# A softmax divided after its values, and weights split by GpSimd, in a gated attention and FFN block on one core

## The chip, the cores and the metric

One core of a Trainium2 chip runs the whole program. The time is device microseconds of one execution. Engines: TensorE (PE in the profile), VectorE (DVE), ScalarE (ACT), GpSimd (POOL), and SyncE (SP), which issues most transfers.

## The reference

Sixteen sequences of 128 tokens with 512 channels. Each goes through an attention block whose keys and values come from a context of 128 channels, and then through an FFN of width 2048.

```python
x = x + tanh(g_xattn) * attention(layernorm(x), ctx_512, ctx_512, q_norm_w, k_norm_w, w_out)
x = x + tanh(g_ffn) * ffn(layernorm(x), W0, bias0, W1, bias1)
# attention: rms norm of q and k, 16 heads of 32 channels on 4 kv heads, rope on q and k,
# softmax(scores / sqrt(32), causal) @ v, then @ w_out.T
# ffn: float16(float16(gelu(float16(x) @ W0.T + bias0)) @ W1.T + bias1)
```

## The kernel before

A sequence fills the 128 partitions. Attention of sequence `s` runs in steps: moments and normalising (VectorE, the inverse root on GpSimd), `rope` (GpSimd), transposes of queries and keys and `scores` (TensorE), `mask_and_max` (VectorE, 16 heads), `exponentials` (ScalarE, 16 heads, with the row sums as a second output), `invert` (VectorE, 8 sums at a time), `scale_probs` (GpSimd, four groups of four heads), `transpose_probs` (TensorE), `copy_probs` from PSUM, `apply_values`, `copy_mixed`, `project`, `add_residual`, and the moments of the second norm.

Sequences 0 to 4 (`EARLY` = 5) run with no FFN work beside them. After them the FFN's products are laid between the attention steps, in places: eight places to a sequence, counted from 0 over all sequences, so `PLACES * 6 + 2` is place 2 of sequence 6. The FFN takes four sequences as one group of 512 tokens, with 16 units of W0 and 16 quarter units of W1. The order on each engine is written out by hand, and every engine runs its own list in order; semaphores join them. A unit of W0 is 8 matmuls of 512 columns (four chunks, a high and a low half).

Each weight chunk is split into a high half in fp32r and the rest (`w_split`): a cast and a subtraction. The W0 chunks 0 to 7 are cast by ScalarE and subtracted by VectorE during sequences 0 to 3 and at sequence 5; chunks 8 to 15 while the units of sequence 5 run. The split W0 is stored and fetched again (`w0_ring`) for the later groups. W1 is loaded into the room of W0 once a chunk's unit is done and its copy is stored; GpSimd casts it and VectorE subtracts (`split_w1`), mostly in sequence 6. In the early sequences `keep_busy` gives TensorE products that nobody reads.

Before a unit's activation on ScalarE comes a wait for `widen` (VectorE, fp16 to fp32r) of three units before, because `hidden16` has three slots.

Of the kernel before, what the change touches and what calls it, by code (L numbers as in the profile page):

```python
# [7 lines left out]
P = 128  # L8
SEQS = 16
D = 512  # L10
# [22 lines left out]

PLACES = 8
# [50 lines left out]
def scaled_before(s):  # L85

    return GROUPS * s - (2 if s > TILES else 0)


def sums_apart(s):  # L90

    return (2, 3) if s < SEQS and first_unit(PLACES * s + 2) else ()

# [6 lines left out]
def build(nc, x, ctx, g_xattn, g_ffn, q_norm_w, k_norm_w, w_out_t, w0_t, bias0_in, w1_t, bias1_in, cos_in, sin_in, out):  # L100
    stack = ExitStack()
    with stack:
# [26 lines left out]
        ident16 = sb("ident16", [P, P], FP16)  # L129
        w_out = sb("w_out", [P, PER_GROUP, D])  # L130
# [39 lines left out]
        ps_x = [bank[:, :].bitcast(FP16)[:, 0:D].rearrange("p (k t) -> p k t", k=KC) for bank in (ps_mixed, ps_proj)]  # L170
# [12 lines left out]
        warm_made = sem("warm_made")  # L183
        const_zeroed = sem("const_zeroed")
# [22 lines left out]
        scaled_by_dve = sem("scaled_by_dve")  # L207
# [12 lines left out]
        x_copied = sem("x_copied")  # L220
        w0_hi_done = sem("w0_hi_done")
        w0_split = sem("w0_split")
        w1_hi_done = sem("w1_hi_done")
# [8 lines left out]
        def x_bank(j):  # L232

            return ps_x[j % 2 if j >= TILES else 1 if j < TILES - 1 else 0]
# [7 lines left out]
        def _(sp):  # L242
# [10 lines left out]
            def store_w0(f):  # L253
                sp.wait_ge(w0_split, f + 1)
                sp.dma_start(w0_split_out[f, :, :], w_split[:, f, :].bitcast(FP32)).then_inc(w0_stored[f], 16)
# [70 lines left out]
        def _(pool):  # L326
# [14 lines left out]
            def rope(s):  # L341
# [12 lines left out]
                if s > EARLY:  # L354
# [3 lines left out]
            def scale_probs(s, g):  # L358
                pool.wait_ge(inverted, 2 * s + g // 2 + 1)
# [3 lines left out]

            def cast_w1(c):
                pool.wait_ge(w1_landed[c], 16)
                nc.gpsimd.tensor_copy(w_split[:, c, 0:D], w_raw[:, c, D:2 * D]).then_inc(w1_hi_done, 1)
# [5 lines left out]
            nc.gpsimd.memset(mixed_t[:, :], 0.0).then_inc(warm_made, 1)  # L372
            pool.wait_ge(const_zeroed, 3)
# [14 lines left out]
            for s in range(SEQS + 1):  # L388
                if s + 1 < SEQS:
                    rope(s + 1)  # L390
                if s > EARLY + 1:
                    for c in W1_CASTS.get(s, ()):
                        cast_w1(c)
# [3 lines left out]
                if s == TILES:  # L397
                    x2_inverse_root(s - 1)
                if s + 2 < SEQS:
                    inverse_root(s + 2)  # L400
                if s > TILES and s % TILES == 0:
                    x2_inverse_root(s - 1)
                if s < SEQS and s != TILES:
# [9 lines left out]
        def _(act):  # L413
# [9 lines left out]
            def copy_probs(s, g):  # L423
                bank = ps_ffn[g % 2] if s < EARLY else ps_scores[g]
                act.wait_ge(probs_transposed, GROUPS * s + g + 1)

                after(act, values_applied, s)
                nc.scalar.activation(probs_t[:, g, :], bank[:, :], ACT.Copy).then_inc(probs_copied[g], 1)  # L428
# [12 lines left out]
            def cast_w0(f):  # L441
                act.wait_ge(w0_raw_landed[f], 16)
                nc.scalar.activation(w_split[:, f, 0:D], w_raw[:, f, D:2 * D], ACT.Copy)\
                    .then_inc(w0_hi_done, 1)

# [33 lines left out]
            for f in W0_CASTS[-1]:  # L479
                cast_w0(f)  # L480
            copy_queries(0)
            for s in range(EARLY):
                if s:
                    copy_probs(s - 1, 2)
                    copy_probs(s - 1, 3)
                if s >= 3:
                    copy_x(s - 3)
                exponentials(s, (0, 1, 2, 3))
                copy_queries(s + 1)
                for f in W0_CASTS.get(s, ()):  # L490
                    cast_w0(f)
                copy_probs(s, 0)
                copy_probs(s, 1)
            copy_probs(EARLY - 1, 2)
            copy_probs(EARLY - 1, 3)
            copy_x(TILES - 2)
            copy_x(TILES - 1)
            for s in range(EARLY, SEQS + 1):
                place = PLACES * s
                if s > EARLY:  # L500
                    if s < SEQS:
                        copy_queries(s)
                    copy_probs(s - 1, 0)
                    copy_probs(s - 1, 2)
# [3 lines left out]
                if s < SEQS:  # L508
# [6 lines left out]
                for p in range(1, PLACES):  # L515
                    activate(place + p)
                    if s == EARLY:
                        cast_w0(SPLIT_EARLY + p)
                    for j, behind in x_transposes(s):
# [6 lines left out]
        def _(dve):  # L526
# [51 lines left out]
            def invert(s, half):  # L578
# [6 lines left out]
                if s == EARLY:  # L585
                    dve.wait_ge(scaled_by_dve, 2)
                nc.vector.reciprocal(inv_sum[:, heads], prob_sum[:, heads]).then_inc(inverted, 1)  # L587

            def copy_probs(s, g):
                bank = ps_ffn[g % 2] if s < EARLY else ps_scores[g]  # L590
# [3 lines left out]
                nc.vector.tensor_copy(probs_t[:, g, :], bank[:, :]).then_inc(probs_copied[g], 1)  # L594
# [5 lines left out]
            def scale_probs(s, g):  # L600
                dve.wait_ge(inverted, 2 * s + g // 2 + 1)
                rows = probs_of(s)[:, g * D:(g + 1) * D].rearrange("p (n k) -> p n k", k=P)
                nc.vector.tensor_tensor(rows, rows, inv_sum[:, g * PER_GROUP:(g + 1) * PER_GROUP].unsqueeze(2)
# [392 lines left out]
```

## Time and profile before

| | |
|---|---|
| Time, median of 3 runs | 423.58 us (421.5 to 423.93) |
| Profiled execution, its own time | 422.77 us |
| Its span | 421.0 us |
| TensorE busy | 396.5 us (94%) |
| VectorE, ScalarE, GpSimd busy | 256.0, 215.6, 171.4 us |
| Mean granted TensorE clock | 0.984 |

The busy share of TensorE counts matmuls whose ends are modelled, and those of `keep_busy` too. The granted clock has two levels here, 1.00 (2.4 GHz) and 0.50 (1.2 GHz); a figure between them for a stretch is a mix of the two. A start time is counted from the start of the span.

### The profile page before, as it was taken

How to read it: one execution, taken by the hardware profiler on the slowest of the kernel's cores; microseconds unless marked ns; L12 is line 12 of the kernel's file. 1: busy time of each engine (PE TensorE's matmuls, PEld its weight loads, DVE VectorE, ACT ScalarE, POOL GpSimd, SP SyncE). 2: the span in 40 equal slices, each digit the busy share in tenths (PEclk: the TensorE clock that was granted, in tenths of full speed). 3: DMA queues.
4: the chain of work that ended last, by engine and by line, in shares of the span. 5: the costliest groups of instructions: out<-in, count | busy, mean ns of one | idle time of the engine just before them, and what ended most of it. 6: DMA issues, size and time to landing. Idle time of an engine off the chain costs nothing.

```text
span 421.0 us, 7026 instructions
## 1 busy us (share of the span) xinstructions
PE 396.5 (94%) x2244; PEld 283.9 (67%) x2244; DVE 256.0 (61%) x959; ACT 215.6 (51%) x665; POOL 171.4 (41%) x178
## 2 busy tenths in 40 slices
PE   8389998999959999999999999999999999999995
PEld 3355556575745777768586777768686767888884
DVE  5898888998898475483947274583845232322121
ACT  2788887968535153574957162675856101333000
POOL 4668883734949345180817254170803100000000
PEclk9799999999997999999999999999999999999999
DMA  6994000499710120437380110246370000683001
GB/s 175 336 370 148 2 3 0 145 366 414 271 50 2 37 77 25 129 129 232 112 269 22 56 59 26 76 144 218 132 255 2 25 26 25 225 292 108 26 25 50
DMA packets 28212, 53.51 MB, mean 127 GB/s; under 512 B 3088, under 2 KB 13456, under 8 KB 28048
## 3 DMA queue, kind: packets, MB, share of 16 engines
q1 hardware_dynamic: 27456, 52.97, 37.3%
q8 instruction: 18, 0.29, 0.3%
q10 hardware_dynamic: 720, 0.10, 0.1%
q14 instruction: 18, 0.15, 0.1%
HBM read 40.48 MB, written 12.58 MB: 126 GB/s over the span
## 4 chain that ended last, share of the span: by engine, by line
PE 65%; ACT 11%; DVE 9%; POOL 8%; issue 5%; DMA 2%; SPq 0%; POOLq 0%; DVEq 0%; ACTq 0%
PE bank L912 29%; PE bank L895 21%; PE bank L858 6%; ACT probs L438 4%; PE bank L812 4%; ACT L468 2%; POOL probs_odd L361 2%; ACT probs L435 2%; PE bank L846 2%; PE bank L830 2%; DVE w_split L641 2%; DMA ctx_ring<-in_ctx 2%; POOL probs L361 2%; DVE probs L564 1%; ACT hidden L464 1%
## 5 line engine op out<-in xcount | busy, mean ns | idle before, releaser
L912 PE MATMUL bank<-w_split,hidden 128*128 128x512 f32 x512 | 130.1, 407 | 0.0
L912 PEld LDWEIGHTS bank<-w_split,hidden 128*128 128x128 f32 x512 | 95.2, 190 | 29.5 <-issue 8.7
L895 PE MATMUL bank<-x_t,w_ring 128*128 128x512 f32 x384 | 93.2, 398 | 0.3
L895 PEld LDWEIGHTS bank<-x_t,w_ring 128*128 128x128 f32 x384 | 71.1, 188 | 21.6 <-issue 5.3
L438 ACT ACTIVATE probs<-probs,minus_max 128x128 f32<-128x128 f32 x176 | 67.9, 388 | 21.0 <-DVE minus_max L564 21.0
L464 ACT ACTIVATE hidden<-bank,bias 128x512 f16<-128x512 f32 x64 | 43.9, 686 | 63.3 <-PE bank L895 58.5
L361 POOL TENSOR_TENSOR probs<-probs,inv_sum 128x512 f32<-128x512 f32 x54 | 61.5, 1159 | 29.8 <-DVE inv_sum L587 29.8
L858 PE MATMUL bank<-w_out,mixed_t 128*128 128x512 f32 x128 | 58.5, 599 | 4.3 <-DVE mixed_t L610 4.2
L656 DVE CAST hidden<-hidden 128x512 fp32r<-128x512 f16 x64 | 32.6, 516 | 49.0 <-ACT hidden L464 49.0
L349 POOL TENSOR_TENSOR qk_cos<-qk_normed,rope_cos 128x640 f32<-128x640 f32 x15 | 23.3, 1556 | 93.5 <-DVE qk_normed L553 93.5
L564 DVE CUSTOM_DVE_ANT_0 probs<-bank,causal 128x128 f32<-128x128 f32 x224 | 49.2, 285 | 9.5 <-PE bank L830 9.5
L666 DVE TENSOR_TENSOR ffn<-bank,bias 128x512 f16<-128x512 f32 x16 | 11.1, 691 | 61.9 <-PE bank L912 61.9
L858 PEld LDWEIGHTS bank<-w_out,mixed_t 128*128 128x128 f32 x128 | 23.5, 189 | 33.7 <-issue 23.0
L451 ACT ACTIVATE x_t<-bank 128x512 fp32r<-128x512 f16 x16 | 9.4, 597 | 53.1 <-PE bank L870 53.1
L895 PE MATMUL bank<-x_t,w_split 128*128 128x512 f32 x128 | 31.7, 400 | 1.6 <-ACT x_t L451 1.2
L438 ACT ACTIVATION_READ_ACCUMULATOR probs<-probs,minus_max 128x1 f32 x176 | 33.1, 188 | 0.0
L895 PEld LDWEIGHTS bank<-x_t,w_split 128*128 128x128 f32 x128 | 23.5, 188 | 10.3 <-issue 2.2
L428 ACT ACTIVATE probs_t<-bank 128x512 f32<-128x512 f32 x42 | 24.4, 600 | 9.8 <-PE bank L812 9.7
L812 PE MATMUL bank<-ident,probs 128*128 128x128 f32 x224 | 28.8, 278 | 0.1
L812 PEld LDWEIGHTS bank<-ident,probs 128*128 128x128 f32 x224 | 25.9, 143 | 1.4 <-POOL probs L361 0.5
L352 POOL TENSOR_TENSOR qk_sin<-qk_normed,rope_sin 128x320 f32<-128x320 f32 x30 | 25.5, 872 | 0.0
L830 PE MATMUL bank<-k_t,q_t 32*128 32x128 f32 x512 | 19.9, 294 | 5.9 <-DVE probs_t L594 5.1
(74 smaller groups left out, 459.4 us busy)
## 6 DMA issues: line engine op xcount, KB each, us to landing
w_ring<-w_split_out SPq DMA_DIRECT2D x48, 512.0 KB, 4.2
w_raw<-in_w_t SPq DMA_DIRECT2D x32, 256.0 KB, 6.5
w_split_out<-w_split SPq DMA_DIRECT2D x16, 512.0 KB, 7.5
x_ring<-in_x SPq DMA_DIRECT2D x16, 256.0 KB, 3.4
out<-x_ring SPq DMA_DIRECT2D x16, 256.0 KB, 2.0
ctx_ring<-in_ctx SPq DMA_DIRECT2D x16, 64.0 KB, 3.4
w_out<-in_w_out_t SPq DMA_DIRECT2D x1, 1024.0 KB, 8.3
norm_w<-in_q_norm_w SPq DMA_DIRECT2D x1, 256.0 KB, 3.4
```

Source lines behind the costliest of these rows:

```text
L352: nc.gpsimd.tensor_tensor(turned[:, :, h, :], halves[:, :, 1 - h, :], table[:, :, h, :], ALU.mult)\
L361: nc.gpsimd.tensor_tensor(rows, rows, inv_sum[:, g * PER_GROUP:(g + 1) * PER_GROUP].unsqueeze(2) .to_broadcast([P, PER_GROUP, P]), ALU.mul ...
L428: nc.scalar.activation(probs_t[:, g, :], bank[:, :], ACT.Copy).then_inc(probs_copied[g], 1)
L438: nc.scalar.activation(row, row, ACT.Exp, bias=minus_max[:, h:h + 1], scale=-1.0, accum_out=prob_sum[:, h:h + 1]).then_inc(exped, 1)
L464: nc.scalar.activation(hidden16[:, n % H16_RING, :], ps_ffn[f % 2][:, :], ACT.Gelu, bias=bias0[:, f:f + 1]).then_inc(hidden_rounded, 1)
L564: nc.vector.tensor_tensor_reduce(out=probs_of(s)[:, h * P:(h + 1) * P], in0=ps_scores[g][:, n * P:(n + 1) * P], in1=causal[:, :], scale=-1 ...
L656: nc.vector.tensor_copy(hidden[:, f, :], hidden16[:, n % H16_RING, :]).then_inc(hidden_ready, 1)
L812: last = nc.tensor.transpose(bank[:, n * P:(n + 1) * P], probs_of(s)[:, h * P:(h + 1) * P], ident[:, :])
L830: last = nc.tensor.matmul(ps_scores[g][:, cols], q_t[rows, cols], k_t[rows, :], start=True, stop=True)
L858: last = nc.tensor.matmul(ps_proj[:, :], mixed_t[:, n * P:(n + 1) * P], w_out[:, n, :], start=(n == 0), stop=(n == PER_GROUP - 1))
L895: last = nc.tensor.matmul(ps_ffn[f % 2][:, :], halves[:, cols], x_t[:, k, :], start=(k == 0 and half == 0), stop=(k == KC - 1 and half == 1))
L912: last = nc.tensor.matmul(ps_ffn[t % 2][:, :], hidden[:, f, t * P:(t + 1) * P], w_split[:, f, half * D:(half + 1) * D], start=(f == 0 and ...
```

## The change

In sequences 0 to 4 the exponentials are no longer divided before their transposes. TensorE multiplies the transposed exponentials by a block of ones (`add_exponentials`), which leaves each head's sum in all 32 rows of the head; VectorE takes the reciprocal of that 128x512 bank (`invert_sums`) and multiplies the mixed values by it in two halves (`scale_mixed`), in the place of `copy_mixed`. The two `invert` and four `scale_probs` of each early sequence, and the accumulated row sums, go away. GpSimd takes both steps of the split of W0 chunks 0 to 7 and the last addition of `rope` from sequence 2 on. All `keep_busy` inside the loop go; ten stand ahead of it. The rows of `x` and `ctx` are loaded ahead of the stores of W0, and the W1 chunks ahead of the first four fetches of the ring. GpSimd casts W1 chunks 0 to 7 and subtracts 6 and 7, ScalarE casts 8 to 15, VectorE subtracts the other 14, and ScalarE makes all four `copy_probs` through sequence 6. The transposes of the normed rows for the FFN use the FFN's banks and are placed later. Numbers of sequences in `scaled_before`, semaphore names and waits follow.

```diff
-W0_CASTS = {-1: range(0, 2), 0: range(2, 5), 1: range(5, 6), 2: range(6, 7), 3: range(7, 8)}
-W0_SUBS = {0: range(0, 5), 5: range(5, 8)}
-W1_CASTS = {5: range(0, 4), 6: range(4, 12), 7: range(12, 16)}
-W1_SUBS_BEHIND = {PLACES * 6 + 2: range(0, 2), PLACES * 6 + 3: range(2, 4), PLACES * 6 + 4: range(4, 6),
-                  PLACES * 6 + 5: range(6, 9), PLACES * 6 + 6: range(9, 12), PLACES * 7 + 1: range(12, 16)}
+W0_SPLITS = {0: (0, 1), 1: (2, 3), 2: (4, 5), 3: (6,), 4: (7,)}
+W1_POOL = 8
+W1_CASTS = {5: range(0, 6), 6: range(6, W1_POOL)}
+W1_POOL_SUBS = range(6, W1_POOL)
+W1_ACT_CASTS = {PLACES * 6 + 4: (8,), PLACES * 6 + 5: (9,), PLACES * 6 + 6: (10,), PLACES * 6 + 7: (11,)}
+W1_SUBS_BEHIND = {PLACES * 6 + 2: (0, 1), PLACES * 6 + 3: (2,), PLACES * 6 + 4: (3,), PLACES * 6 + 5: (4,),
+                  PLACES * 6 + 6: (5,), PLACES * 7: (8, 9), PLACES * 7 + 1: range(10, 16)}
...
+def copied_by_act(s):
+    return (0, 1, 2, 3) if s < EARLY + 2 else (0, 2)
...
             load(5)
-            for f in range(5):
-                store_w0(f)
             for f in range(12, FC):
                 load_w0(f)
-            for f in range(5, SPLIT_EARLY):
-                load(f + 1)
+            for s in range(6, X_RING):
+                load(s)
+            for f in range(SPLIT_EARLY):
                 store_w0(f)
-            load(9)
-            for f in range(W0_RING):
-                fetch_w0(1, f)
             for c in range(FC):
                 if SPLIT_EARLY + c < FC:
                     store_w0(SPLIT_EARLY + c)
                 load_w1(c)
+            for f in range(W0_RING):
+                fetch_w0(1, f)
...
-                if s > EARLY:
+                if s > 1:
                     pool.wait_ge(rope_products, 3 * s)
                     nc.gpsimd.tensor_tensor(qk_cos[:, :], qk_cos[:, :], qk_sin[:, :], ALU.add).then_inc(roped, 1)
...
+            def split_w0(f):
+                pool.wait_ge(w0_raw_landed[f], 16)
+                nc.gpsimd.tensor_copy(w_split[:, f, 0:D], w_raw[:, f, D:2 * D]).then_inc(w0_hi_early, 1)
+                pool.wait_ge(w0_hi_early, f + 1)
+                nc.gpsimd.tensor_tensor(w_split[:, f, D:2 * D], w_raw[:, f, D:2 * D],
+                                        w_split[:, f, 0:D].bitcast(FP32), ALU.subtract).then_inc(w0_split_early, 1)
...
+            for s in range(EARLY):
+                rope(s + 1)
+                for f in W0_SPLITS[s][:1] if s < TILES else ():
+                    split_w0(f)
+                inverse_root(s + 2)
+                for f in W0_SPLITS[s][1:]:
+                    split_w0(f)
+                if s:
+                    x2_inverse_root(s - 1)
+            for f in W0_SPLITS[TILES]:
+                split_w0(f)
+            for s in range(EARLY, SEQS + 1):
                 if s + 1 < SEQS:
                     rope(s + 1)
-                if s > EARLY + 1:
-                    for c in W1_CASTS.get(s, ()):
...
-                    if h // PER_GROUP in sums_apart(s):
+                    if s < EARLY or h // PER_GROUP in sums_apart(s):
...
-            for f in W0_CASTS[-1]:
-                cast_w0(f)
             copy_queries(0)
             for s in range(EARLY):
-                if s:
-                    copy_probs(s - 1, 2)
-                    copy_probs(s - 1, 3)
+                exponentials(s, (0, 1, 2, 3))
                 if s >= 3:
                     copy_x(s - 3)
-                exponentials(s, (0, 1, 2, 3))
                 copy_queries(s + 1)
-                for f in W0_CASTS.get(s, ()):
-                    cast_w0(f)
-                copy_probs(s, 0)
-                copy_probs(s, 1)
-            copy_probs(EARLY - 1, 2)
-            copy_probs(EARLY - 1, 3)
+                for g in range(GROUPS):
+                    copy_probs(s, g)
...
-                    copy_probs(s - 1, 0)
-                    copy_probs(s - 1, 2)
+                    for g in copied_by_act(s - 1):
+                        copy_probs(s - 1, g)
                     activate(place)
                     if s < SEQS and first_unit(place):
                         load_table(ACT.Exp, 2 * s)
-                if s < SEQS:
+                if s == EARLY + 2:
+                    cast_w1(12)
+                    cast_w1(13)
+                    exponentials(s, (0, 1))
+                    cast_w1(14)
+                    cast_w1(15)
+                    exponentials(s, (2, 3))
+                elif s < SEQS:
...
+            def invert_sums(s):
+                dve.wait_ge(sums_made, s + 1)
+                after(dve, mixed_copied, s)
+                nc.vector.reciprocal(inv_early[:, :], sums_bank(s)[:, :]).then_inc(sums_inverted, 1)
+            def scale_mixed(s):
+                dve.wait_ge(sums_inverted, s + 1)
+                dve.wait_ge(values_applied, s + 1)
+                after(dve, projected, s)
+                for half, made in ((0, mixed_begun), (1, mixed_copied)):
+                    cols = slice(half * D // 2, (half + 1) * D // 2)
+                    nc.vector.tensor_tensor(mixed_t[:, cols], ps_mixed[:, cols], inv_early[:, cols], ALU.mult)\
+                        .then_inc(made, 1)
...
+            normalise(1)
             for s in range(EARLY):
-                normalise(s + 1)
-                mask_and_max(s, (0, 1))
+                mask_and_max(s, (0,))
                 if s:
-                    copy_mixed(s - 1)
+                    invert_sums(s - 1)
+                mask_and_max(s, (1,))
+                if s:
+                    scale_mixed(s - 1)
                 mask_and_max(s, (2, 3))
-                invert(s, 0)
-                add_rope(s + 1)
-                if s < TILES:
-                    moments(s + 2)
+                if s == 0:
+                    add_rope(s + 1)
+                moments(s + 2)
                 if s >= 2:
                     normalise_x2(s - 2)
                 if s:
                     add_residual(s - 1)
+                    x2_statistics(s - 1)
+                normalise(s + 2)
                 if s == TILES:
-                    x2_statistics(s - 1)
-                invert(s, 1)
-                if s == TILES:
-                    scale_probs(s, 2)
-                    scale_probs(s, 3)
                     normalise_x2(s - 1)
-                    moments(s + 2)
-                elif s:
-                    x2_statistics(s - 1)
-                for f in W0_SUBS.get(s, ()):
-                    split_w0(f)
             for s in range(EARLY, SEQS + 1):
                 place = PLACES * s
                 if s > EARLY:
-                    copy_probs(s - 1, 1)
-                    copy_probs(s - 1, 3)
+                    for g in range(GROUPS):
+                        if g not in copied_by_act(s - 1):
+                            copy_probs(s - 1, g)
                     widen(place)
                 finish(place)
-                if s + 1 < SEQS:
+                for c in W1_SUBS_BEHIND.get(place, ()):
+                    split_w1(c)
+                if EARLY < s and s + 1 < SEQS:
                     normalise(s + 1)
+                if s == EARLY:
+                    invert_sums(s - 1)
                 if s < SEQS:
                     mask_and_max(s, (0, 1))
                     if s == EARLY:
                         mask_and_max(s, (2, 3))
-                copy_mixed(s - 1)
                 if s == EARLY:
+                    scale_mixed(s - 1)
                     invert(s, 0)
-                    for f in W0_SUBS.get(s, ()):
-                        split_w0(f)
                     widen(place)
                     split_w0(SPLIT_EARLY)
-                elif s < SEQS:
-                    mask_and_max(s, (2, 3))
-                    invert(s, 0)
+                else:
+                    copy_mixed(s - 1)
+                    if s < SEQS:
+                        mask_and_max(s, (2, 3))
+                        invert(s, 0)
                 for c in W1_SUBS_BEHIND.get(place + 1, ()):
...
+            def add_exponentials(s):
+                for g in range(GROUPS):
+                    pe.wait_ge(probs_copied[g], s + 1)
+                if s == 0:
+                    pe.wait_ge(ones_made, 1)
+                if sums_bank(s) is ps_proj:
+                    pe.wait_ge(residual_added, s)
+                for g in range(GROUPS):
+                    last = nc.tensor.matmul(sums_bank(s)[g * HD:(g + 1) * HD, :], ones[:, :], probs_t[:, g, :],
+                                            start=True, stop=True)
+                last.then_inc(sums_made, 1)
...
-                pe.wait_ge(mixed_copied, s + 1)
+                if s < EARLY:
+                    pe.wait_ge(mixed_begun, s + 1)
+                else:
+                    pe.wait_ge(mixed_copied, s + 1)
                 after(pe, residual_added, s)
...
+            keep_busy(ps_ffn[0], 10)
             for s in range(EARLY):
                 if s:
+                    add_exponentials(s - 1)
                     apply_values(s - 1)
+                    if s >= 3:
+                        transpose_x(s - 3, s)
                     project(s - 1)
                 transpose_qk(s + 1)
-                transpose_probs(s, (0, 1))
+                transpose_probs(s, range(GROUPS))
                 scores(s + 1)
-                transpose_probs(s, (2, 3))
-                if s >= 2:
-                    transpose_x(s - 2, s)
+            transpose_x(TILES - 2, TILES)
+            add_exponentials(TILES)
             transpose_x(TILES - 1, TILES)
+            apply_values(TILES)
             for s in range(EARLY, SEQS + 1):
                 place = PLACES * s
                 if s > EARLY:
@@ -948,7 +1041,8 @@
                 unit(place)
                 if EARLY < s < SEQS:
                     scores(s)
-                apply_values(s - 1)
+                if s > EARLY:
+                    apply_values(s - 1)
                 unit(place + 1)
                 project(s - 1)
...
```

## Rows read from the trace of the kernel before

**Rows 1.** Stretches of the span: from:to, length, busy us (count) by engine, PEclk, DMA share, GB/s.
```profile
14.00:18.00 4.00, 0.19 (x8) 0.00 (x0) 3.97 (x34) 3.16 (x17) 3.19 (x3) 0.71 1.06 352
...
42.00:53.50 11.50, 10.57 (x82) 6.45 (x81) 10.21 (x51) 9.93 (x41) 9.41 (x10) 1.00 0.01 2
...
121.00:126.00 5.00, 0.04 (x1) 0.00 (x0) 5.00 (x11) 0.42 (x1) 0.00 (x0) 0.89 0.00 0
...
126.00:133.00 7.00, 6.88 (x49) 4.46 (x50) 5.25 (x37) 4.29 (x23) 6.22 (x7) 0.59 0.01 2
```

**Rows 2.** All engines in order of time, end of the W0 units.
```profile
122.55 1.88 DVE L641 TENSOR_TENSOR w_split<-w_raw,w_split 128x512 fp32r<-128x512 f32 x3
...
124.69 1.28 DVE L594 COPY probs_t<-bank 128x512 f32<-128x512 f32 x2
...
126.12 2.09 PE L830 MATMUL bank<-k_t,q_t 32*128 32x128 f32 x32 [5.08 <-DVE probs_t L594]
```

**Rows 3.** All engines in order of time, sequence 0, then sequence 5.
```profile
14.51 0.28 DVE L564 CUSTOM_DVE_ANT_0 probs<-bank,causal 128x128 f32<-128x128 f32 x1
...
73.29 0.28 DVE L564 CUSTOM_DVE_ANT_0 probs<-bank,causal 128x128 f32<-128x128 f32 x1
...
76.67 0.68 DVE L610 COPY mixed_t<-bank 128x512 f32<-128x512 f32 x1
...
79.17 1.28 ACT L468 ACT_TABLE_LOAD   x1
...
81.30 7.57 PE L895 MATMUL bank<-x_t,w_split 128*128 128x512 f32 x32
```

**Rows 4.** VectorE in order of time, one early period: start us, us, line, operation.
```profile
42.17 0.69 DVE L529 BATCH_NORM_STATS2 x_sums<-x_ring 128x6 f32<-128x512 f32 x1
...
43.75 0.69 DVE L631 TENSOR_SCALAR x_normed<-x_ring,x_moments,x_rnorm 128x512 f16<-128x512 f32 x1
...
44.36 0.74 DVE L615 SCALAR_TENSOR_TENSOR x_ring<-bank,tanh_gates,x_ring 128x512 f32<-128x512 f32 x1
...
45.02 0.19 DVE L587 RECIPROCAL inv_sum<-prob_sum 128x8 f32<-128x8 f32 x1
...
45.13 0.70 DVE L620 BATCH_NORM_STATS2 x_sums<-x_ring 128x6 f32<-128x512 f32 x1
...
46.08 0.15 DVE L624 TENSOR_SCALAR x_radicand<-x_moments 128x1 f32<-128x1 f32 x1
...
46.16 0.55 DVE L549 TENSOR_SCALAR qk_normed<-x_ring,x_moments,rnorm 128x512 f32<-128x512 f32 x1
...
46.62 1.06 DVE L553 TENSOR_SCALAR qk_normed<-ctx_ring,rnorm 128x128 f32<-128x128 f32 x1
```

**Rows 5.** Groups by line: engine, names, shapes, xcount, busy us, mean ns, idle before.
```profile
L435 ACT ACTIVATE probs<-probs,minus_max 128x128 f32<-128x128 f32 x48 | 14.6, 387 | 0.0
...
L361 POOL TENSOR_TENSOR probs<-probs,inv_sum 128x512 f32<-128x512 f32 x54 | 61.5, 1159 | 29.8 <-DVE inv_sum L587 29.8
...
L438 ACT ACTIVATE probs<-probs,minus_max 128x128 f32<-128x128 f32 x176 | 67.9, 388 | 21.0 <-DVE minus_max L564 21.0
...
L366 POOL CAST w_split<-w_raw 128x512 fp32r<-128x512 f32 x16 | 12.6, 821 | 9.7 <-DMA w_raw<-in_w_t 9.7
```

**Rows 6.** TensorE and ScalarE in order of time, one early period.
```profile
37.95 1.06 PE L846 MATMUL bank<-probs_t,ctx_ring 128*32 128x512 f32 x8
...
39.82 3.70 PE L858 MATMUL bank<-w_out,mixed_t 128*128 128x512 f32 x8 [0.81 <-DVE mixed_t L610]
...
43.91 1.04 PE L812 MATMUL bank<-ident,probs 128*128 128x128 f32 x8
...
44.00 0.60 ACT L419 ACTIVATE q_t<-bank 128x512 f32<-128x512 f32 x1
...
44.87 1.17 PE L830 MATMUL bank<-k_t,q_t 32*128 32x128 f32 x32
...
45.17 1.08 ACT L428 ACTIVATE probs_t<-bank 128x512 f32<-128x512 f32 x2
```

More of the change, by code:

```diff
@@ L129, in build @@
         ident16 = sb("ident16", [P, P], FP16)
+        ones = sb("ones", [P, HD])
+        inv_early = sb("inv_early", [P, D])
         w_out = sb("w_out", [P, PER_GROUP, D])
@@ L169, in build @@
         ps_ffn = banks[6:]
-        ps_x = [bank[:, :].bitcast(FP16)[:, 0:D].rearrange("p (k t) -> p k t", k=KC) for bank in (ps_mixed, ps_proj)]
+        ps_early = (ps_ffn[0], ps_ffn[1], ps_mixed, ps_ffn[0])
+        ps_x = [bank[:, :].bitcast(FP16)[:, 0:D].rearrange("p (k t) -> p k t", k=KC)
+                for bank in (ps_mixed, ps_proj, *ps_ffn)]
         x_landed = [sem(f"x_landed{r}") for r in range(X_RING)]
@@ L372, in _ @@
             nc.gpsimd.memset(mixed_t[:, :], 0.0).then_inc(warm_made, 1)
+            nc.gpsimd.memset(ones[:, :], 1.0).then_inc(ones_made, 1)
             pool.wait_ge(const_zeroed, 3)
@@ L396, in _ @@
                     scale_probs(s, 1)
[L397 to L398 removed]
                 if s + 2 < SEQS:
                     inverse_root(s + 2)
[L401 removed]
+                if s % TILES == 0:
                     x2_inverse_root(s - 1)
[L403 removed]
+                if s < SEQS:
                     scale_probs(s, 2)
@@ L423, in copy_probs @@
             def copy_probs(s, g):
-                bank = ps_ffn[g % 2] if s < EARLY else ps_scores[g]
+                bank = ps_early[g] if s < EARLY else ps_scores[g]
                 act.wait_ge(probs_transposed, GROUPS * s + g + 1)
                 after(act, values_applied, s)
+                if s <= EARLY:
+                    after(act, sums_made, s)
                 nc.scalar.activation(probs_t[:, g, :], bank[:, :], ACT.Copy).then_inc(probs_copied[g], 1)
@@ L444, in cast_w0, with cast_w1 @@
                     .then_inc(w0_hi_done, 1)
+            def cast_w1(c):
+                act.wait_ge(w1_landed[c], 16)
+                nc.scalar.activation(w_split[:, c, 0:D], w_raw[:, c, D:2 * D], ACT.Copy).then_inc(w1_hi_act, 1)
             def copy_x(j):
@@ L518, in _ @@
                         cast_w0(SPLIT_EARLY + p)
+                    for c in W1_ACT_CASTS.get(place + p, ()):
+                        cast_w1(c)
                     for j, behind in x_transposes(s):
@@ L796, in transpose_probs @@
                 for g in groups:
-                    bank = ps_scores[g]
                     if s < EARLY:
-                        bank = ps_ffn[g % 2]
-                        if g < 2:
-                            after(pe, probs_copied[g + 2], s)
-                        else:
-                            pe.wait_ge(probs_copied[g - 2], s + 1)
-                            keep_busy(bank, 1)
-                    if s == TILES and g >= 2:
-                        pe.wait_ge(scaled_by_dve, g - 1)
+                        bank = ps_early[g]
+                        pe.wait_ge(exped, HEADS * s + (g + 1) * PER_GROUP)
+                        if g == 0:
+                            after(pe, x_copied, s - 2)
+                        if g == 3:
+                            pe.wait_ge(probs_copied[0], s + 1)
                     else:
+                        bank = ps_scores[g]
                         pe.wait_ge(scaled, scaled_before(s) + g + 1)
@@ L850, in project @@
             def project(s):
-                pe.wait_ge(mixed_copied, s + 1)
+                if s < EARLY:
+                    pe.wait_ge(mixed_begun, s + 1)
+                else:
+                    pe.wait_ge(mixed_copied, s + 1)
                 after(pe, residual_added, s)
-                if s < TILES:
-                    after(pe, x_copied, s - 1)
                 if s == 0:
                     pe.wait_ge(w_out_landed, 16)
+                if s == EARLY - 1:
+                    pe.wait_ge(mixed_copied, s + 1)
                 for n in range(PER_GROUP):
+                    if s < EARLY and n == PER_GROUP // 2:
+                        pe.wait_ge(mixed_copied, s + 1)
                     last = nc.tensor.matmul(ps_proj[:, :], mixed_t[:, n * P:(n + 1) * P], w_out[:, n, :],
```

75 lines of the change are left out of this document (46 added, 29 removed).

## The prediction

> **What bounds the kernel now.** I read the stretches first. In the steady part of the early sequences, 42 to 53.5 [rows 1], a sequence takes 11.5 us and TensorE is "busy" 10.57 of it, but many of those products are `keep_busy`. The chain of waits there is made of the useful steps: GpSimd's rope and four scalings, then transposes, copies, values, `copy_mixed` and `project`. Later TensorE is the bound, with one hole. At the end of the W0 units VectorE still subtracts W1 chunks, three in the row at 122.55, before its two `copy_probs` at 124.69; TensorE stands 5.08 us for them [rows 2]. The clock falls in that hole, and the next 7 us run at a mean of 0.59 [rows 1]. So the early sequences and this hole are the two places where the change can pay or cost. Sequences 8 to 15 keep their order.
>
> **The price that decides: a reciprocal of 128x512.** The trace has none. It has the copy of a 128x512 bank at 0.68 us (76.67, [rows 3]) and a reciprocal of 128x8 at 0.19 us [rows 4]. A `TENSOR_SCALAR` of one column takes 0.15, and the next instruction starts 0.08 after it (46.08 to 46.16); behind the reciprocal the next starts 0.11 after it (45.02 to 45.13). Seven more columns cost 0.03 to 0.04 us, so 4.3 to 5.7 ns a column. A simple operation has (0.68 - 0.15) / 512 = 1.0 ns. With 0.15 fixed, 512 columns come to 2.35 to 3.1 us. I take 2.8. The lower bound of the whole cost is the copy's 0.68, which would need the eight columns to say nothing.
>
> The Trainium skill ("VectorE: DVE Perf Modes", First, the fixed hardware budget) says that the reciprocal is an iterative divide with a repeat count of 8. If that means eight clocks of its 0.96 GHz for each column, my estimate from the page is 4.3 us and the total would be about 429. The trace speaks against it by a little: eight columns would take 0.21 us by that rule, and the row has 0.19.
>
> **Sequence 0.** The first mask starts at 14.51 as before [rows 3]. Exponentials without a sum pass at 14.6 / 48 = 0.305 us each, those with one at 67.9 / 176 = 0.385 [rows 5], so sixteen of the first end at about 19.8, and queries and keys are copied by 20.6. `add_rope` and three transposes of groups are done by then. Copy 0, the last group's transposes and the scores follow: scores of sequence 1 end at about 22.7. VectorE no longer subtracts five W0 chunks here.
>
> **One period, full clock.** Count from the end of `scores(s)`, t = 0.
> - ScalarE copies groups 1 to 3 until 0.1 (two copies 1.08 us [rows 6]). The products with ones are of the form of `apply_values`, 1.06 us, so the sums stand at 1.2; values end at 2.2.
> - VectorE masks group 0 until 0.95, takes the reciprocal from 1.3 to 4.1, masks group 1 until 4.9 (16 masks take 76.67 - 73.29 = 3.38 us [rows 3]), and scales the first half until 5.3.
> - `project` and the transposes of queries take 43.91 - 39.82 = 4.1 us [rows 6]: 9.4. Three groups of transposes follow until 10.8 (eight transposes 1.04), beside the copies of queries and keys (from 44.00 to 45.17, 1.2 us) and copy 0, which ends at about 10.8. The fourth group and scores (1.17) end at 12.4.
>
> **One period, VectorE's own sum.** Masks 3.38; reciprocal 2.75 to the next start; two halves of scaling 0.7; moments 43.75 - 42.17 = 1.58; `normalise_x2` 0.61; residual 0.66; second moments 1.03 [rows 4]; wait for the sums 0.3. `normalise` is 0.46 plus 0.28 (by the mask of as many columns, 14.51 [rows 3]) or plus 1.06 as at 46.62, where GpSimd was scaling beside it; GpSimd will be at work there nearly always now. That is 12.5, and a like delay of `normalise_x2` makes 13.0. I take 13.0. GpSimd: rope with its addition has 1920 columns, 4.4 us at the scaling's 1.16 / 512 a column; two chunks at 0.82 for the cast and 1.16 for the subtraction (nearest row: the scaling) are 4.0 [rows 5]. That leaves 4.6 us of 13.0 for two roots of one or two columns, so GpSimd is covered by VectorE's period; what it does to VectorE is the 1.06 above. The removed scaling, 4 x 1.16 = 4.6 us a sequence, is therefore replaced by a longer chain: 13.0 against 11.5.
>
> **To the third W0 unit.** Four periods: 22.7 + 52.0 = 74.7. A transpose for the FFN and the last sums take 1.4, the reciprocal 2.8, and the way to the first exponential 0.4; then mask and exponentials of sequence 5 run together: eight at 0.385 and eight at 0.305 are 5.5. The table load is 1.28 [rows 3], and the first unit's activation 0.6, by the copy of as many columns [rows 6], with 0.2 between them. The last `scale_mixed` and `project` of an early sequence (until 11.9 after 74.7) and the first two units lie beside it. The third unit starts at 74.7 + 12.2 = 86.9; before it started at 81.30 [rows 3]. **Loss 5.6 us.** Behind it TensorE had work without a pause in both, and VectorE's list there is the same.
>
> **The hole.** VectorE has six subtractions where it had twelve within sequence 6 and no copies ahead of `scores(7)`; ScalarE has four copies (2.2 us) beside a W0/W1 unit of 1.9 us, and four casts beside units in which it has 0.7 us of work each. GpSimd casts 2 and subtracts 2 where it cast 8. Gone are the 5.08 us and the clock's (1 - 0.59) x 7 = 2.87 us; TensorE will still wait about 0.3 us for ScalarE's copies. Six subtractions in sequence 7 stand behind the masks; their first user is the unit after `project`, which covers them. W1 loads: their stores and loads meet an emptier queue, because the x rows and the first eight stores of W0 have left it; if they came late, ScalarE's casts would hold the exponentials of sequence 7, and I leave that to the range. The first ring fetches move behind them; they are first read by the second FFN group in sequence 9, so they cost nothing. **Gain 7.6 us.**
>
> Sum: 422.77 + 5.6 - 7.6 = 420.8 us for the profiled execution. The median of the runs, 423.58, lies 0.8 above that execution, so **421.6 us**. One per cent, 4.2 us, is about what a measurement of this kernel can tell from no change.
>
> **Rivals.**
> - *The reciprocal is as cheap as a copy*, 0.68. Then the period is bound by VectorE at 10.9 and TensorE at 10.3, say 10.7: 4 x 2.3 + 2.1 = 11.3 less, 410.3 us. Against it stand the 0.03 to 0.04 us of eight columns; for it, that these are near the resolution of the rows. 0.13.
> - *The clock falls while TensorE waits for the reciprocal* (slower). With `keep_busy` gone TensorE stands from 2.2 to 5.4 in each period. In [rows 1] the stretch 14 to 18 is at 0.71: 2.3 us at the low clock in the 3.8 us after the work ended. The stretch 121 to 126 is at 0.89, 1.1 us low. So it fell 1.5 and 3.9 us after the work ended; 3.2 lies between. One fall costs from 1.7 us (project at half speed) to 2.9 (126 to 133), mean 2.3. With four falls, 421.6 + 9.2 = 430.8. Beyond one per cent from three falls on. 0.2. One or two falls stay in my range.
> - *The hole is only half closed*: seven steps of `widen` and six subtractions still end after the units, 3.8 us back, 425.4. Against it: 5 us of subtraction are taken away. 0.1.
> - *The reciprocal costs more than my rows say*, 3.8 us: (0.20 - 0.15) / 7 = 7 ns a column with the rounding against me. Five times 1.0 us, 426.6. 0.07.
>
> **How the numbers follow.** The forecast itself has 0.5 and spans 417 (periods of 12.4, a sequence 5 that gains from the emptier queue) to 426 (two falls of the clock). Faster by over 1% (below 419.3) takes all of the first rival and four tenths of the forecast: 0.33. Slower by over 1% (above 427.8) takes most of the clock rival and a little of the others: 0.2. Within 1%: 0.47. For 8 in 10 the range reaches down to the first rival, 409.5, and up to 428, part of the clock rival.
>
> **What would show it.** The reciprocal's mean in its group: 2.8 us; below 1 the first rival holds. Starts of the masks of sequences 2 to 5 13.0 us apart. The granted clock between 25 and 75: 1.00 without falls. The third W0 unit at 86.9, and no idle over 1 us before `scores(7)`. I am wrong if VectorE is not the longest engine in the early periods, or if the W1 chunks come late from the transfers.

## The result and the profile after

The changed kernel takes 430.25 us (median of 4, 429.28 to 430.66), the kernel before 423.55 beside it: ratio 1.0165, 95% interval 1.0128 to 1.0201. It is slower; whether by 2% the interval leaves open. The forecast was 421.6 and the range ended at 428.0. The span of the profiled execution went from 421.0 to 427.5 us.

Stretches of the kernel after, with the columns of [rows 1]: the first wait's surroundings, two early periods, and sequence 7.

```profile
14.00:18.00 4.00, 4.00 (x33) 3.47 (x26) 3.93 (x33) 2.95 (x11) 3.11 (x3) 1.00 1.05 365
...
29.00:34.50 5.50, 5.49 (x11) 2.43 (x12) 3.54 (x25) 2.75 (x10) 3.24 (x5) 0.69 0.97 288
34.50:49.30 14.80, 11.04 (x82) 5.96 (x80) 11.99 (x50) 7.73 (x22) 10.08 (x11) 0.88 0.42 169
49.30:64.00 14.70, 11.27 (x87) 6.36 (x86) 12.15 (x50) 8.37 (x24) 9.06 (x9) 0.88 0.19 74
...
131.50:155.30 23.80, 23.80 (x148) 17.13 (x147) 19.14 (x65) 15.25 (x48) 10.86 (x10) 1.00 0.32 117
```

The ten products ahead of the loop keep the clock at 1.00 from 14 to 18 (0.71 before, [rows 1]). But these two early periods are 14.8 and 14.7 us and not 11.5 (the fourth is 15.7), and their clock is 0.88.

In order of time, kernel after: the first period's reciprocal and what waits for it; the scores that end sequence 0 and the first, second and fourth period; then sequence 5 and the ends of the hole.

```profile
22.04 1.17 PE L893 MATMUL bank<-k_t,q_t 32*128 32x128 f32 x32
...
24.49 3.35 DVE L656 RECIPROCAL inv_early<-bank 128x512 f32<-128x512 f32 x1
...
29.01 5.40 PE L936 MATMUL bank<-w_out,mixed_t 128*128 128x512 f32 x8 [3.95 <-DVE mixed_t L665]
...
36.84 1.17 PE L893 MATMUL bank<-k_t,q_t 32*128 32x128 f32 x32
...
51.44 1.17 PE L893 MATMUL bank<-k_t,q_t 32*128 32x128 f32 x32
...
81.49 1.17 PE L893 MATMUL bank<-k_t,q_t 32*128 32x128 f32 x32
...
91.55 5.37 PE L936 MATMUL bank<-w_out,mixed_t 128*128 128x512 f32 x8 [2.37 <-DVE mixed_t L665]
...
96.35 11.52 PE L981 MATMUL bank<-x_t,w_split 128*128 128x512 f32 x48
...
131.40 0.60 PE L850 MATMUL bank<-ident,qk_cos 128*128 128x128 f32 x4
...
135.65 1.17 PE L893 MATMUL bank<-k_t,q_t 32*128 32x128 f32 x32
...
155.17 0.60 PE L850 MATMUL bank<-ident,qk_cos 128*128 128x128 f32 x4
```

Read the 3.95 in brackets with the 5.40 beside it. TensorE stands 3.95 us for the scaling behind the reciprocal, the clock falls, and `project` takes 5.40 us where it took 3.70 [rows 6]. In the next three periods it takes 5.40, 5.15 and 6.50 us. The third W0 unit starts at 96.35 against 81.30 [rows 3], a loss of 15.0 us.

When does the clock fall? Stretches of the first wait, of the start of `project` behind it, and of what follows:

```profile
25.10:29.00 3.90, 0.00 (x0) 0.00 (x0) 3.90 (x11) 1.12 (x5) 3.82 (x5) 1.00 1.14 298
29.00:30.40 1.40, 1.39 (x3) 0.68 (x4) 1.40 (x12) 1.17 (x5) 1.32 (x2) 1.00 0.99 289
30.50:33.50 3.00, 3.00 (x5) 1.21 (x4) 1.98 (x13) 1.48 (x6) 0.90 (x3) 0.50 0.96 263
```

The clock is still 1.00 through the wait and for the first 1.4 us of `project`; the low level lies in the work behind. In the second period and in sequence 5 it also fell after `project` had begun, in the third and fourth periods while TensorE still waited.

The hole is gone: the scores at 135.65 carry no bracket (5.08 before, [rows 2]), and the clock is 1.00. From the query transposes of sequence 7 to those of sequence 8 it is 155.17 - 131.40 = 23.8 us. Before, the same two rows are

```profile
116.71 0.60 PE L786 MATMUL bank<-ident,qk_cos 128*128 128x128 f32 x4
...
148.29 0.60 PE L786 MATMUL bank<-ident,qk_cos 128*128 128x128 f32 x4
```

They start 31.6 us apart, so 7.8 us are won.

### The profile page after: what moved, and what is told of

It reads as the page before. It is cut to its first block, busy times and chain, and to the rows that moved or that the text cites. A ratio compares the mean times of both kernels' runs of the same rounds, so it can differ in the third digit from the quotient of the medians.

```text
span 427.5 us, 6979 instructions
## 1 busy us (share of the span) xinstructions
PE 401.7 (94%) x2268; PEld 283.3 (66%) x2268; DVE 254.5 (60%) x939; ACT 210.8 (49%) x589; POOL 167.3 (39%) x175
## 4 chain that ended last, share of the span: by engine, by line
PE 76%; ACT 9%; DVE 7%; issue 5%; DMA 1%; POOL 1%; SPq 0%; DVEq 0%; ACTq 0%; POOLq 0%
PE bank L1001 28%; PE bank L981 23%; PE bank L936 12%; PE bank L875 6%; ACT probs L487 3%; DVE probs L617 3%; ACT L521 2%; PE bank L893 2%; ACT probs L484 2%; PE bank L850 1%; PE bank L918 1%; ACT hidden L517 1%; DMA ctx_ring<-in_ctx 1%; PE bank L955 1%; DVE probs_odd L617 1%
## 5 line engine op out<-in xcount | busy, mean ns | idle before, releaser
L1001 PE MATMUL bank<-w_split,hidden 128*128 128x512 f32 x512 | 128.8, 403 | 0.0
L1001 PEld LDWEIGHTS bank<-w_split,hidden 128*128 128x128 f32 x512 | 94.2, 188 | 28.5 <-issue 8.1
L936 PE MATMUL bank<-w_out,mixed_t 128*128 128x512 f32 x128 | 67.9, 680 | 17.5 <-DVE mixed_t L665 16.9
L936 PEld LDWEIGHTS bank<-w_out,mixed_t 128*128 128x128 f32 x128 | 26.9, 217 | 51.3 <-issue 28.5
L390 POOL TENSOR_TENSOR probs<-probs,inv_sum 128x512 f32<-128x512 f32 x44 | 47.1, 1092 | 28.6 <-DVE inv_sum L638 28.5
L487 ACT ACTIVATE probs<-probs,minus_max 128x128 f32<-128x128 f32 x128 | 49.5, 388 | 13.5 <-DVE minus_max L617 13.4
L484 ACT ACTIVATE probs<-probs,minus_max 128x128 f32<-128x128 f32 x96 | 29.4, 387 | 9.9 <-DVE minus_max L617 9.9
L875 PE MATMUL bank<-ident,probs 128*128 128x128 f32 x224 | 27.3, 273 | 0.0
L477 ACT ACTIVATE probs_t<-bank 128x512 f32<-128x512 f32 x46 | 25.4, 615 | 2.8 <-PE bank L875 2.7
L875 PEld LDWEIGHTS bank<-ident,probs 128*128 128x128 f32 x224 | 24.9, 141 | 0.8 <-issue 0.7
L466 ACT ACTIVATE q_t<-bank 128x512 f32<-128x512 f32 x16 | 9.5, 595 | 31.0 <-PE bank L850 31.0
```

The source lines that it names most:

```text
L390: nc.gpsimd.tensor_tensor(rows, rows, inv_sum[:, g * PER_GROUP:(g + 1) * PER_GROUP].unsqueeze(2) .to_broadcast([P, PER_GROUP, P]), ALU.mul ...
L484: nc.scalar.activation(row, row, ACT.Exp, bias=minus_max[:, h:h + 1], scale=-1.0)\
L487: nc.scalar.activation(row, row, ACT.Exp, bias=minus_max[:, h:h + 1], scale=-1.0, accum_out=prob_sum[:, h:h + 1]).then_inc(exped, 1)
L875: last = nc.tensor.transpose(bank[:, n * P:(n + 1) * P], probs_of(s)[:, h * P:(h + 1) * P], ident[:, :])
L936: last = nc.tensor.matmul(ps_proj[:, :], mixed_t[:, n * P:(n + 1) * P], w_out[:, n, :], start=(n == 0), stop=(n == PER_GROUP - 1))
L1001: last = nc.tensor.matmul(ps_ffn[t % 2][:, :], hidden[:, f, t * P:(t + 1) * P], w_split[:, f, half * D:(half + 1) * D], start=(f == 0 and ...
```

## The experiments

**Keep TensorE busy in the wait.** Theory A: two prices, the reciprocal itself and the clock that falls in the wait for it. Rival B: the low clock lies beside VectorE's own work and costs little. Seven products that nobody reads go ahead of `project` in four periods.

```diff
             def project(s):
+                after(pe, residual_added, s)
+                if s < EARLY - 1:
+                    keep_busy(ps_proj, 7)
                 if s < EARLY:
                     pe.wait_ge(mixed_begun, s + 1)
```

> The changed kernel with seven products that nobody reads put between apply_values and project in sequences 0 to 3 (not in 4). Theory A, two prices in each early period: the reciprocal of 128x512 takes 3.35 us, and TensorE's clock falls in the wait for it, which stretches project from 3.70 to 5.40 us. Then the clock stays at 1.00, project is back at 3.7 us, and four periods fall from about 14.8 to 13.1 to 13.6 us, so 430.2 - 4 x 1.2 to 1.7 = 423.5 to 425.5. Theory B, the low clock lies beside VectorE's own 13.5 us and costs little: above 428. The reciprocal itself stays 3.35.

Measured 422.27 us (10 runs), 0.9991 of before (0.9977 to 1.0006). That is 8.0 us below the changed kernel, a little past A's figure (7.4 us when each is taken against its own runs of the kernel before). Two periods of it, then the projects, the third W0 unit and the scores of sequence 7:

```profile
34.50:47.40 12.90, 12.36 (x93) 7.75 (x92) 11.97 (x50) 7.73 (x24) 9.76 (x11) 1.00 0.45 182
47.40:60.30 12.90, 12.54 (x97) 7.93 (x96) 12.20 (x50) 8.21 (x25) 8.86 (x9) 1.00 0.21 84
```
```profile
41.61 3.70 PE L938 MATMUL bank<-w_out,mixed_t 128*128 128x512 f32 x8 [0.53 <-DVE mixed_t L665]
...
54.52 3.70 PE L938 MATMUL bank<-w_out,mixed_t 128*128 128x512 f32 x8 [0.34 <-DVE mixed_t L665]
...
83.61 3.67 PE L938 MATMUL bank<-w_out,mixed_t 128*128 128x512 f32 x8 [2.38 <-DVE mixed_t L665]
...
87.34 11.18 PE L983 MATMUL bank<-x_t,w_split 128*128 128x512 f32 x48
...
128.77 1.17 PE L893 MATMUL bank<-k_t,q_t 32*128 32x128 f32 x32 [2.60 <-ACT probs_t L477]
```

The clock is 1.00, `project` 3.70, the period 12.9. B falls: VectorE is not the longer chain; the whole 1.8 us a period was TensorE's. The last wait, that of sequence 4's `project` (the row at 83.61, 2.38 us), has no products in it, and there too the project now takes 3.67 us instead of 5.37. So an equal wait of 2.4 us went with a fall in one kernel and without one in the other. The third W0 unit starts at 87.34, 9.0 us earlier than in the changed kernel. Not all of it reaches the total: the scores of sequence 7 wait 2.60 us again (the row at 128.77), so part of the hole is back.

**A copy in the place of the reciprocal.** This kernel leaves the division out: it multiplies by the sums. Only its time is of use.

```diff
-                nc.vector.reciprocal(inv_early[:, :], sums_bank(s)[:, :])
+                nc.vector.tensor_copy(inv_early[:, :], sums_bank(s)[:, :])
```

> The changed kernel with a copy of the same 128x512 bank in the place of the reciprocal, so the early sequences are multiplied by the sums and not divided by them. Theory A: the instruction falls from 3.35 to 0.68 us, the wait of TensorE to about 1.2 us, the clock does not fall, and the period goes from 14.8 to the next bound, 10.7 to 11.0 us. With sequence 5 that is 4 x 3.9 + 4 = 19 to 20 us less, 410 to 411. Theory B, the early order with GpSimd's splits costs by itself (GpSimd beside VectorE, ScalarE's four copies in a row): the period stays above 12.5 and the time above 418.

Measured 409.94 us, 0.9687 (0.9654 to 0.9719), as A has it.

```profile
36.29 3.70 PE L936 MATMUL bank<-w_out,mixed_t 128*128 128x512 f32 x8 [1.13 <-DVE mixed_t L665]
...
46.58 3.70 PE L936 MATMUL bank<-w_out,mixed_t 128*128 128x512 f32 x8 [0.80 <-DVE mixed_t L665]
...
74.18 11.18 PE L981 MATMUL bank<-x_t,w_split 128*128 128x512 f32 x48
```

The period is 46.58 - 36.29 = 10.3 us, a little below A's figure. One instruction was worth 20.3 us. Up to the third W0 unit it is 96.35 - 74.18 = 22.2 us, and the kernel with products in the wait, which has the reciprocal and no fall, had 9.0 of these; later some is lost again, because sequence 7 waits for ScalarE's copies here too. B is out: the rest of the early order (GpSimd's splits, four copies in a row) runs faster than the 11.5 us of before.

**The reciprocal in halves.** All is computed; each half is followed by its half of the scaling.

```diff
+                for half in range(2):
+                    cols = slice(half * D // 2, (half + 1) * D // 2)
+                    nc.vector.reciprocal(inv_early[:, cols], sums_bank(s)[:, cols]).then_inc(sums_inverted, 1)
...
+                    nc.vector.tensor_tensor(mixed_t[:, cols], ps_mixed[:, cols], inv_early[:, cols], ALU.mult)\
+                        .then_inc(mixed_copied if half else mixed_begun, 1)
```

> The changed kernel with the reciprocal cut in two halves of 256 columns, each followed at once by its half of the scaling, and the second group's masks behind both; all is computed. Theory A: the first half costs 1.8 us, TensorE waits about 1.4 us in place of 4.0 and its clock stays up; the bound is then VectorE's sum of about 13.5 us a period, so 430.2 - 4 x 1.3 - 1.5 = 423 to 424. If the width of the reciprocal were covered and only the wait counted, the period would fall to 12.5 and the time to 419. If neither counts, 430.

Measured 422.72 us (10 runs), 0.9997 (0.9985 to 1.0009). Projects of it and the group of its reciprocals (min/median/max in ns):

```profile
38.72 4.10 PE L941 MATMUL bank<-w_out,mixed_t 128*128 128x512 f32 x8 [1.61 <-DVE mixed_t L663]
...
51.32 4.11 PE L941 MATMUL bank<-w_out,mixed_t 128*128 128x512 f32 x8 [1.50 <-DVE mixed_t L663]
```
```profile
L658 DVE RECIPROCAL inv_early<-bank x10: 1745/1745/1758, 24.1 to 77.5; 128x256 f32<-128x256 f32 x10
```

TensorE waits 1.6 us and then once within `project` (4.1 and not 3.7), its clock stays at 1.00 in these periods, and a period is 12.4 to 13.4 us. The result agrees with A, and VectorE is the bound as A says: it works 15.72 of the 16.00 us from 36 to 52. The two widths also give the slope: (3358 - 1745) / 256 = 6.3 ns a column.

**The W1 part alone, on the kernel before.** The early sequences stay as they were, W1 is split as in the change, and the transfers are ordered as in the change but for the W0 stores.

> The kernel before with the W1 part alone: loads of W1 ahead of the ring fetches, x rows ahead of the last stores, W1 cast by GpSimd and ScalarE and subtracted by VectorE and GpSimd, four copies by ScalarE through sequence 6. Theory A: the idle time of 5.1 us and its low clock go, 7.6 us less than before, 415.5 to 416.5; the third W0 unit stays at 81 us. Theory C, the hole was closed by the early stores of W0 and by the late start of the units more than by the split's new owners: less than half of it, above 419.

Measured 415.91 us, 0.9832 (0.9812 to 0.9853). The change of W1 is a clear gain by itself, 7.0 us beside its runs of before.

```profile
115.87 0.60 PE L819 MATMUL bank<-ident,qk_cos 128*128 128x128 f32 x4
...
121.69 1.17 PE L863 MATMUL bank<-k_t,q_t 32*128 32x128 f32 x32 [1.49 <-ACT probs_t L442]
...
141.34 0.60 PE L819 MATMUL bank<-ident,qk_cos 128*128 128x128 f32 x4
```

Sequence 7 takes 25.5 us, 1.7 more than in the changed kernel: 1.49 us of waiting for ScalarE's copies are back. W1 comes less early relative to the units here; how that reaches the copies is read in the next kernel.

**Which half of the W1 part: the owners or the loading?** First the W1 part with the four ring fetches left ahead of the W1 loads, then the changed kernel with the old owners of W1 and the new order of transfers.

```diff
+            for f in range(W0_RING):
+                fetch_w0(1, f)
             for c in range(FC):
...
                 load_w1(c)
-            for f in range(W0_RING):
-                fetch_w0(1, f)
```

> The kernel before with the W1 part, but the first four ring fetches (2 MB) stay ahead of the W1 loads. If VectorE's subtractions and copies made the hole and the transfers were covered, the time is that of the W1 part alone, 415.9, within 1 us. If the earlier loading carries the gain, casts on GpSimd and ScalarE come late, ScalarE's copies for the scores of sequence 7 with them, and the time is 418 or more.

> The changed kernel with the W1 part of the kernel before (GpSimd casts all, VectorE subtracts all, two copies on VectorE); the early sequences and the order of transfers are those of the change. Two parts that add up: the early part alone costs 430.2 - 415.9 = 14.3 us more than the kernel before, so 423.6 + 14.3 = 437.9, and the idle time before the scores of sequence 7 is back at about 5 us. If the later start of the units (W1 landed by then) closes the hole by itself, 431 to 433.

The first measured 420.87 us (0.995, 0.993 to 0.997), the second 433.18 (1.0245, 1.0225 to 1.0265). The scores of sequence 7 in each:

```profile
124.15 1.17 PE L863 MATMUL bank<-k_t,q_t 32*128 32x128 f32 x32 [2.61 <-ACT probs_t L442]
```
```profile
138.45 1.59 PE L889 MATMUL bank<-k_t,q_t 32*128 32x128 f32 x32 [3.24 <-DVE probs_t L642]
```

The earlier loading is worth 5.0 us of the 7.0, which I had put at nothing. The way from the transfers to the 2.61 us can be read in the first of the two kernels, on GpSimd, VectorE and ScalarE in order of time:

```profile
103.96 0.62 POOL L376 CAST w_split<-w_raw 128x512 fp32r<-128x512 f32 x1 [1.54 <-DMA w_raw<-in_w_t]
...
114.84 0.55 POOL L348 TENSOR_TENSOR x_rnorm<-x_radicand,minus_half 128x1 f32<-128x1 f32 x1
...
115.42 0.81 DVE L658 TENSOR_SCALAR x_normed<-x_ring,x_moments,x_rnorm 128x512 f16<-128x512 f32 x1 [2.51 <-POOL x_rnorm L348]
...
117.74 0.69 ACT L482 ACTIVATE hidden<-bank,bias 128x512 f16<-128x512 f32 x1 [3.58 <-DVE hidden L686]
...
121.93 2.08 ACT L442 ACTIVATE probs_t<-bank 128x512 f32<-128x512 f32 x4
```

GpSimd waits for the transfers of W1 before five of its casts, 9.2 us in all. Behind the casts stand its rope, its scalings and the inverse root of the second norm. VectorE waits 2.51 us for that root, so its `widen` is late, ScalarE waits 3.58 us for it before an activation, and the copies behind come late. ScalarE's own casts waited for no transfer. With the loading of the change (the W1 part alone) VectorE's wait for the root is 1.44 us beside TensorE's 1.49; in the changed kernel there is neither.

With the old owners the wait is 3.24 and not 5.08 us, and the time is 2.9 us above the changed kernel, not 7.7. Loading and owners are not additive: each works on the same hole. What the later start of the units does there is not separated from the loading: no kernel has the new loading and the old owners with units at 81 us.

**The kernel before without its extra products** (`keep_busy` left out of the early loop).

> The kernel before without its keep_busy products in the early loop; all else and all results as before. Theory A says that the fall needs the 3.95 us wait of the changed kernel: here the longest waits in a period become about 1.9 us before project and 1 us elsewhere, the clock stays at 1.00 between 30 and 65 and the time at 423.6. Rival: the products kept the clock up in the kernel before too, and what the change took away with them is at fault by itself: project at 5.4 us in each period, 4 x 1.7 = 6 to 7 us more, 430.

Measured 423.39 us (10 runs), 1.0001 (0.9975 to 1.0027).

```profile
30.00:45.00 15.00, 12.91 (x94) 7.58 (x96) 13.88 (x69) 13.99 (x60) 12.43 (x13) 1.00 0.46 148
45.00:60.00 15.00, 11.28 (x117) 7.09 (x113) 13.88 (x68) 12.15 (x45) 12.91 (x13) 1.00 0.01 3
```

No fall in these periods and no loss. The products were not needed beside waits of that length (2.04 us before the first `project`, 0.8 us before the others); they are needed beside the 3.95 us that the reciprocal makes.

**Invert few columns, then spread them.** The sums come from the exponentials again; one reciprocal of 128x16 inverts them, and TensorE spreads them over the rows of the bank, where the products with ones had been. ScalarE copies the bank; in the second kernel VectorE does.

```diff
-                nc.vector.reciprocal(inv_early[:, :], sums_bank(s)[:, :]).then_inc(sums_inverted, 1)
+                nc.vector.reciprocal(inv_sum[:, :], prob_sum[:, :]).then_inc(sums_inverted, 1)
...
+                        last = nc.tensor.matmul(sums_bank(s)[g * HD:(g + 1) * HD, n * P:(n + 1) * P],
+                                                inv_sum[:, h:h + 1].to_broadcast([P, HD]), ident[:, :],
+                                                start=True, stop=True)
...
+                nc.scalar.activation(inv_early[:, :], sums_bank(s)[:, :], ACT.Copy).then_inc(inv_copied, 1)
```

> The changed kernel, but the row sums of sequences 0 to 4 come from the exponentials again, one reciprocal of 128x16 inverts them, TensorE spreads the inverse with 16 products (the inverse column over 32 columns, against the identity) in the place of the four products with ones, and ScalarE copies the spread bank to SBUF. All is computed. If the width of the reciprocal was the cause (0.1 us for 16 columns beyond the fixed part, by 6.3 ns a column), the period falls from 14.8 to about 10.3 us, where ScalarE's sixteen exponentials with sums, its queries and five copies add up to the bound: 430.2 - 4 x 4.5 - 4 + 1.3 for the first sequence = 409.5. If any division behind the values makes the chain long (one more engine between values and project), the period stays above 12 and the time above 416.

> The same with the spread inverse copied by VectorE between the second group's masks and the scaling. ScalarE then has 9.7 us a period and VectorE 9.5 to 10.3. If ScalarE is the bound of the one before it, 2 us less than that; if GpSimd's 10 us or TensorE's chain of about 10 us is, the same within 1 us.

Measured 412.03 us (0.9747, 0.9706 to 0.9787) and 411.83 (0.9753, 0.9691 to 0.9814). Both beat both kernels. The first of them:

```profile
37.60 3.70 PE L944 MATMUL bank<-w_out,mixed_t 128*128 128x512 f32 x8 [1.29 <-DVE mixed_t L674]
...
43.32 0.25 DVE L665 RECIPROCAL inv_sum<-prob_sum 128x16 f32<-128x16 f32 x1
...
48.06 3.70 PE L944 MATMUL bank<-w_out,mixed_t 128*128 128x512 f32 x8 [0.95 <-DVE mixed_t L674]
...
119.20 1.17 PE L900 MATMUL bank<-k_t,q_t 32*128 32x128 f32 x32 [1.95 <-ACT probs_t L478]
```

The period is 48.06 - 37.60 = 10.5 us, and 11.0 in the last two. The time is 2.5 us above my figure. Part of that are these periods, and part the 1.95 us in the last row: the units start so early that W1 is late for them, and VectorE waits 2.44 us for the root behind GpSimd's casts. The engine that copies makes no difference, so ScalarE is not the bound of the period.

## Why the prediction was wrong

Three terms of the sum, by the profiled executions:

| Term | Forecast | Measured |
|---|---|---|
| Early sequences, to the third W0 unit | 86.9 | 96.35 |
| Hole | 7.6 gained | 7.8 gained |
| Net of the two | 2.0 gained | 7.2 lost (15.0 less 7.8; the spans differ by 6.5) |

- **The step that failed is the period of 13.0 us**, taken at full clock from VectorE's own sum. "I take 13.0" held that sum above TensorE's 12.4. Measured it is (81.49 - 22.04) / 4 = 14.9, so 7.5 us over four, and the longer path is TensorE's with its wait. That chain itself was right: 12.4 with the reciprocal at 3.35 is 12.95, and the kernel with products in the wait has 12.9. The other 1.9 us is the clock, which the sum put at nothing.
- **VectorE's sum** was too long where it charged 1.06 us for the context's normalising beside GpSimd, and a like delay for `normalise_x2`. After the first period they took 0.28 (a row below) and 0.54 us. By the forecast's own sum, with these and a reciprocal of 3.35 us, VectorE comes to 12.3, below TensorE's 12.95, so the 13.0 was near the right length by luck.

```profile
36.72 0.28 DVE L606 TENSOR_SCALAR qk_normed<-ctx_ring,rnorm 128x128 f32<-128x128 f32 x1
```

- **The clock was my rival, and it should have been the forecast.** I had priced one fall at 1.7 to 2.9 us and given three or more falls 0.2. They came in all four periods and in sequence 5. My own rows allowed it: a fall 1.5 us after the work ended [rows 1]. Its time, 430.8, is close to the measured 430.25, and I had ended the range at 428, below it. The nearness is in part luck: by my own terms a fall of 2.3 us takes the chain from 12.4 to 14.7, only 1.7 above 13.0, so four falls give 428.4; the dearer reciprocal and a fifth fall are not in it, and a fall cost 1.9 us a period and not 2.3.
- **The reciprocal** cost 3.35 us against 2.8. The bound of 3.1 was too low, because I took durations rounded to 0.01 us and divided a 0.03 us difference by seven. The 3.8 of the fourth rival would have held it. The reading that mattered, that it is several times a copy, was right. The cheap reciprocal is refuted by the 3358 ns.
- **Sequence 0** ended its scores at 22.04 + 1.17 = 23.2, 0.5 us later than I said. **Sequence 5** took 96.35 - 82.66 = 13.7 us against 12.2: the reciprocal's 0.55 and a `project` of 5.37 us that ended after the first activation.
- **The hole** was right in size, and wrong in its reason. I credited VectorE's and ScalarE's parts and said that the ring fetches "cost nothing". Their place is worth 5.0 us where the units start at 81 us. The transfers were late, but not for the chunk's reader; they were late for GpSimd's casts, which stand ahead of an inverse root that VectorE, then ScalarE's copies, wait for. The size was met with units that start 15 us late. With units at 81 us sequence 7 gains 31.6 - 25.5 = 6.1 us, so part of the match is luck too.
- GpSimd was covered, as forecast: in a period of 14.8 us it works 10.1.

## What to carry to other kernels

When an edit makes the array engine wait longer in each turn of a loop than it waited there before, and as long as waits behind which the trace already shows a fall, charge the low clock for the work behind it as part of the forecast, not as an accident. Before a division is moved behind a product, count how many columns the reciprocal will have there: invert where the sums are one column a row, and spread the result afterwards. In a queue that runs in order, ask of an earlier transfer what stands behind its waiter, and not only who reads the data.

## What the runs showed of the hardware

- The reciprocal on VectorE takes 0.25 us for 128x16, 1.75 for 128x256 and 3.36 for 128x512: 0.15 us and 6.2 to 6.3 ns a column. A copy of 128x512 in its place took 0.69 us. The Trainium skill ("VectorE: DVE Perf Modes", First, the fixed hardware budget) speaks of an iterative divide with a repeat count of 8. The measured 3.36 us lies between my estimate from that page (4.3 us) and my 2.8; it agrees with neither.
- TensorE's clock went to its low level, 0.50, at each of the five waits of the changed kernel, 2.4 to 4.0 us long by the chain: twice in the wait, three times up to 1.4 us after work had begun again. `project` behind them took 5.2 to 6.5 us instead of 3.70. Over the traces of all eleven kernels, from 14 us to the last stores, each wait of 3.2 us or more had such a fall (3.24 and 3.69 us are the shortest), and none of 2.04 us or less had one. Of six waits between 2.37 and 2.61 us four had a fall and two, both in the kernel with products in the wait, had none. What decides between these is not settled.
- A weight operand that repeats one column 32 times by its access pattern ran at the pace of the `scores` products: 16 of them in 1.08 us.
